# Graph attention layer: the scatter stage's places and ranks, one group later in VectorE's and TensorE's orders

## The edit

The ranks get lag 1 in TensorE's program for 0, so `rank_edges` of a group stands behind the `product` of the same group. The places get lag 2 in VectorE's program for 1, so `find_place` of a group stands right behind the `line` of the same group in the near form. The instructions and buffers are the same ones.

```diff
@@ TensorE
                 def program(near):
                     steps = [(0, turn_feat)] + [(0, turn_hot)] * near
-                    steps += [(1, lambda i, u: product(i, u, near)), (0, rank_edges)]
+                    steps += [(1, lambda i, u: product(i, u, near)), (1, rank_edges)]
                     staggered(pe, N_IT, steps)
@@ VectorE
                     if near:
                         staggered(dve, N_IT, [(0, one_hot), (0, split_window), (0, split_rest),
-                                              (2, line), (1, find_place), (0, aside)])
+                                              (2, line), (2, find_place), (0, aside)])
...
-                        staggered(dve, N_IT, [(1, find_place), (1, add_gathered), (2, line), (0, aside)])
+                        staggered(dve, N_IT, [(2, find_place), (1, add_gathered), (2, line), (0, aside)])
```

## The computation

```python
h = relu(layernorm(x))
ni, nj = h[src], h[dst]
hidden = leaky_relu(ni @ ni_w.T + ni_b + nj @ nj_w.T + nj_b + edge @ e_w.T + e_b)   # (E, 8, 16)
logits = einsum('ehd,hd->eh', hidden, attn_proj)
score  = softmax of logits over the edges of one src (segment max, exp, segment sum)
msg    = (concat([nj, edge]) @ msg_w.T + msg_b) * score per head
out    = x + segment_sum(msg, src) @ out_w.T + out_b
```

## Where the time went without the edit

| what | value |
|---|---|
| median of three runs | 1994.35 us (1992.94 to 1997.64) |
| the profiled execution's own time | 1999.63 us |
| its span | 1997.3 us |
| GpSimd busy | 1159.2 us (58%) |
| VectorE busy | 1475.0 us (74%) |
| TensorE matmul busy | 1656.3 us (83%) |
| busy from 700 to 1000 us: TensorE, VectorE, ScalarE, GpSimd | 265.44, 212.30, 120.79, 230.23 us of 300 |

### Its profile

One profiled execution on the slowest core, in us unless ns is written; L12 is line 12 of the kernel. 1 busy time (PEld: TensorE's weight loads), 2 busy tenths in 40 slices (PEclk: granted clock), 3 DMA queues, 4 the chain that ended last, 5 costly groups with the idle time before them and its releaser, 6 DMA issues. The chain is left out here.

```text
span 1997.3 us, 53387 instructions
## 1 busy us (share of the span) xinstructions
PE 1656.3 (83%) x13461; PEld 1338.0 (67%) x13462; DVE 1475.0 (74%) x3879; ACT 816.8 (41%) x1429; POOL 1159.2 (58%) x1711
## 2 busy tenths in 40 slices
PE   0869998898898888888888757888888856888886
PEld 0527776676676666666776646777777745777776
DVE  4547877777677677777676545888888897888886
ACT  0144444343344343334344325667666632222222
POOL 0006777777777777777777762222222216777775
PEclk9999999999999999999999878999999988999998
DMA  3035665555555555555555645666666627888783
GB/s 102 32 109 178 193 187 181 181 186 188 179 186 181 186 189 186 181 184 189 182 181 187 143 134 143 155 154 152 155 153 152 155 69 187 205 206 210 203 206 90
DMA packets 363287, 330.66 MB, mean 166 GB/s; under 512 B 36442, under 2 KB 311196, under 8 KB 363250
## 3 DMA queue, kind: packets, MB, share of 16 engines
q1 hardware_dynamic: 262290, 186.00, 36.3%
q0 software_dynamic: 37632, 112.05, 15.3%
q10 hardware_dynamic: 63328, 32.19, 6.3%
HBM read 208.06 MB, written 122.44 MB: 165 GB/s over the span
## 5 line engine op out<-in xcount | busy, mean ns | idle before, releaser
L819 POOL DMA_INDIRECT sorted_rows<-rows,place x784 | 790.7, 1009 | 255.7 <-issue 198.1
L931 PE MATMUL psum<-w_edge,feat_t 128*128 128x256 f32 x1568 | 494.3, 398 | 0.0
L872 ACT COPY rows<-psum 128x1024 f32<-128x1024 f32 x196 | 198.5, 1013 | 551.1 <-PE psum L937 343.0
L937 PE MATMUL psum<-windows,dst_hot_t 128*128 128x256 bf16 x2352 | 406.1, 281 | 0.0
L937 PEld LDWEIGHTS psum<-windows,dst_hot_t 128*128 128x128 bf16 x2352 | 232.6, 99 | 137.7 <-issue 10.8
L1554 PE MATMUL psum<-wm,one_s 128*128 128x136 f32 x1792 | 267.1, 292 | 45.9 <-DVE one_s L1572 39.7
L1539 POOL TENSOR_TENSOR wm<-msg,wm 128x512 f32<-128x512 f32 x224 | 235.8, 1059 | 102.5 <-ACT wm L1517 95.9
L1554 PEld LDWEIGHTS psum<-wm,one_s 128*128 128x128 f32 x1792 | 223.7, 191 | 89.2 <-issue 74.0
L931 PEld LDWEIGHTS psum<-w_edge,feat_t 128*128 128x128 f32 x1568 | 246.3, 196 | 12.3
L1197 POOL TENSOR_TENSOR rel_bf<-half,tile_base 128x4 bf16<-128x4 f32 x224 | 45.2, 202 | 316.2 <-DMA half<-sorted_rows 316.2
L1166 PE MATMUL psum<-nodes,one_t 128*128 x1792 | 221.7, 220 | 0.0
(11 more groups left out here) (177 smaller groups left out, 2799.2 us busy)
## 6 DMA issues: line engine op xcount, KB each, us to landing
half<-sorted_rows SPq DMA_DIRECT2D x448, 140.0 KB, 2.7
feat<-in_edge_attr SPq DMA_DIRECT2D x195, 256.0 KB, 3.0
msg<-sorted_rows ACTq DMA_DIRECT2D x224, 128.0 KB, 3.2
msg<-sorted_rows SPq DMA_DIRECT2D x224, 128.0 KB, 3.2
windows<-dst_table SPq DMA_DIRECT2D x196, 128.0 KB, 2.1
sorted_rows<-rows,place POOLq DMA_INDIRECT x784
dst_table<-bm_out SPq DMA_DIRECT2D x50, 128.0 KB, 1.7
node_a<-in_x SPq DMA_DIRECT2D x24, 128.0 KB
```

The source lines that it names most:

```text
L819: nc.gpsimd.indirect_dma_start(out=t.rows[:, :], out_offset=bass.IndirectOffsetOnAxis(ap=place[:, u, j:j + 1], axis=0), in_=rows[:, u, j * ...
L872: nc.scalar.copy(rows_view(u), prod_view(u)).then_inc(rows_ready[u], 1)
L931: last = nc.tensor.matmul(to, feat_t[:, u % 2, j * P:(j + 1) * P], t.w_edge[:, :], start=True, stop=not near)
L937: last = nc.tensor.matmul(to, dst_hot_t[:, u % 2, j * P:(j + 1) * P], part, start=False, stop=k == 2)
```

## Measured

New time over old: 1.0063, so slower.

The kernel took 2008.57 us (2006.71 to 2009.27, four runs) beside 1995.15 us (1992.94 to 1997.64) for the kernel before: a ratio of 1.0063, 95% interval [1.0048, 1.0078]. It is slower, by 13.4 us, and outside the predicted range.

The account below looks back on a forecast made before the run. The prediction took GpSimd's issue of indirect stores to bound the scatter stage. It added 0.8 us at the opening and 1.1 us near the end to 1994.35 us, giving 1996.2; it predicted 1996 us, range 1991 to 2001.

Parts of the forecast that it names:

- What sets the pace: Scatter stage: GpSimd's issue of 784 indirect stores bounds it, 1009 ns each plus about 0.30 us, about 5.2 us per group.
- VectorE's saved waits: VectorE, scatter stage: the place loses waits for landings, such as one of 1.96 us, with no gain in kernel time.
- The opening: Start of the scatter stage: place about 1.4 us later, first product some 0.8 us sooner; net about +0.8 us.
- The restart near the end: Long gap near the scatter stage's end: calls restart near 1157.6 for 1156.55, as place follows line; +1.1 us.
- the rival: GpSimd's calls: 31 us above the floor come from VectorE's timing, a quarter avoided; 1988 us; faster by over 0.2%: 0.08.

## Looking back

### Why the prediction was wrong

**The main cause.** GpSimd's 784 indirect stores set the pace of the scatter stage, and the new order made them longer. A call that starts while VectorE is inside an instruction with two operands in SBUF is held: it ends some 0.85 us after that instruction. In three traces of the old order 191, 200 and 182 calls met such an instruction, in two of the new one 259 and 265; the calls' time above their floor (0.972 us a call, the shortest in the trace) rose from 28.7, 28.3 and 28.8 us in three traces to 34.7 and 36.1 us in two. The means, 28.6 and 35.4, are 6.8 us apart, and the stage grew by 7.4 us, from a mean of 1047.0 to 1054.4. This is the largest part of the change that the traces show, and about half of the 13.4 us that were timed; the rest is told at the end of this section. That such instructions hold the calls was shown by leaving three of the five kinds out, the one-hot and the two splits of the window: the calls stood 5.8 us above the floor, and the old order took 1970.95 us for 1995.99. That the order acts by where the instructions fall, and not by itself, follows from leaving the second split alone out: the new order then had the shorter calls (27.9 for 31.1 us) and the timed distance was 2.3 us.

The Trainium skill bears on it: its page "SBUF — State Buffer", section "Who interferes with whom", says that a VectorE instruction with two SBUF inputs contends with a GpSimd instruction that reads SBUF, while a reduction, or an instruction with at most one SBUF input outside the two-port modes, does not. By that rule, the trace agrees: of 1097 calls that met a kind with two SBUF operands 854 ran over 1.00 us, of 1175 that met a reduction or a read from PSUM 3 did. The same section reports that `tensor_tensor` did not stall the issue of DMAs; here it did, by up to 0.5 us a call, and the measurement decides.

**What sets the pace: right.** The prediction said that GpSimd's issue bounds the stage and that GpSimd waits only at the opening and near the end. The trace after has the same: one gap of 3.93 us near the end, all others at about 0.3 us.

**VectorE's saved waits are off the path: right.** The place lost its waits for landings, 143.7 us from 200 to 1000 us, and nothing became faster. The place, now behind the line, still came in time in the steady part.

**The opening: right in kind, too small, and one term failed.** Forecast +0.8 us: the place 1.4 us behind the line, less 0.8 us by which TensorE would reach its first product sooner without the ranks ahead of it. (These two terms give 0.6.) The place did end 1.38 us behind the line. The 0.8 us did not come: the first product began 6.59 us after the memset of `rows` for 6.68, since the ranks had held TensorE for 0.47 us only, and 0.38 of that went to edge features that came later for the first two groups. The first call came 14.8 us after the memset of `rows` for 13.4, and 14.1 and 13.4 in the two other traces of the old order; 15.6 in the other of the new. The means are 1.6 us apart.

**The restart near the end: the step right, its effect swamped.** Forecast +1.1 us, since line and place now both follow the awaited copy. From the end of that copy to the first call it took 3.30 us for 2.27, +1.03. But the gap in which it lies is set by how a delay in the landings of GpSimd's stores falls on the groups, and that varies. In five of nine traces (the two with half of the change aside) ScalarE waited 14.16 to 18.82 us for one group, in the other four at most 11.53 us for one, mostly with a second wait beside it (10.83 and 6.66 us in one). The gaps were 4.3, 2.1 and 6.1 us in the old order, 3.6 and 2.4 in the new.

**The step that failed.** The prediction said that the change comes to 1.9 us, from the opening and the restart alone, and so took the length of GpSimd's calls as a constant of both orders. It saw that the calls stood 31 us above the floor (28.7 by the trace) and ascribed that to VectorE's timing, but let it act only as the rival by which the kernel would become faster. The sum had no term for the other direction, +6.8 us, more than three times the 1.9 us of the two terms that it did have. With it the forecast would have been about 2003 us, which is still 5.6 us short of the 2008.57 measured.

**What stays open.** The traces account for 7 to 8 us of a timed distance of 13.4 us in the first comparison (and of 9.0 us between the two orders when the second split writes its whole width). The kernel before, timed again beside the experiments, had medians from 1995.99 to 1999.26 us, so that 13.4 us is itself uncertain by some microseconds; the kernel after was timed in one comparison only. The three traced executions of the old order took 1999.63, 1998.46 and 2000.91 us, above the medians of 1995.15, 1996.18 and 1999.50 us; what their faster executions save was not traced. In each of the four pairs of an old and a new order the timed distance is larger than the traced difference in the calls: by 7.4 us for the change itself, 1.7 with the wide write, 5.5 with the second split left out and 7.7 with three instructions left out. The opening gives 1.1 to 2.2 us of that. So the new order seems to cost something besides the calls, and beyond the opening no cause of it is shown. The gap near the end is a candidate: with nearly all holds gone, 5.9 of 7.9 us between the two orders lay in it (0.42 and 6.29 us), and 8.4 us were timed. The delay fell on one group, with 14 us or more, in two of five traces of the old order and three of four of the new one, too few to say that the order decides it, and moving the small stores was not tried.

### What to carry to other kernels

When GpSimd's DMA issue is the bottleneck, its mean per call is a term of the sum like any other: compare it with the shortest call, see what VectorE was doing when long calls started, and expect any reordering of VectorE to move it, either way. Instructions of VectorE with two SBUF operands are the ones to look at there: taking three of them away was worth 25.0 us, more than the 13.4 us between these two orders. Whether merging them or feeding them from PSUM gives as much was not tried. Before tying a long instruction to the neighbour that ends with it, check the others that stand at a fixed distance from that neighbour: the first suspect here was innocent.

### What the runs showed of the hardware

- An indirect store's issue takes 0.972 us on GpSimd, and up to 1.496 us when it starts inside a VectorE instruction with two SBUF operands; it then ends about 0.85 us after that instruction. Of the calls that met one, all 815 that started more than 0.045 us behind the instruction's start and more than 0.165 us before its end were held, and 813 of them ended 0.81 to 0.86 us after it. A call that starts between instructions is not held, also when such an instruction begins during it: all 1588 stayed below 1.00 us.
- The type and spacing of the second split's output played no part: written as f32 over the whole tile instead of bf16 into its low halves, the calls were 790.8 us in all for 790.7 in the old order.
- Three small stores of unit tables, issued within 2 us, came shortly before a delay in the landings of GpSimd's stores: ScalarE's copy waited 14.16 to 18.82 us for one group in five of nine traces, and 10.83 and 6.66 us for two in another. With three of VectorE's instructions left out the first of the stores went out at 1105.09 us instead of 1132.88 and the awaited copy came at 1123.33 instead of 1153.27. That the stores cause it was not tested.
- Moving ranks or places alone by one group cost 23% and 29%, though neither adds an instruction: two engines that each stand one body behind the other's need run in turns.
